# Odd adjacency tiles issued from ScalarE's queue instead of SyncE's

## The chip, the cores and the metric

The kernel runs on the 8 cores of one Trainium2 chip, one of eight batch items on each core. Nothing is exchanged between cores. The time is that of the slowest core, in microseconds (us) of the device. Engines are named as in the profile: PE is TensorE, PEld its weight load, DVE is VectorE, ACT is ScalarE, POOL is GpSimd and SP is SyncE, which here does nothing but issue DMAs.

## The reference, cut to what matters

`x` is [8, 1024, 128] in float32, `adj` a sparse symmetric 0/1 matrix [1024, 1024]. Two graph layers, each with a residual and a layer norm:

```python
def _L0_gnn_ref(x, adj, others_weight, self_weight, att_weight):
    h = x @ others_weight
    u1, u2 = h @ att_weight[:128, 0], h @ att_weight[128:, 0]
    e = u1[:, idx1] + u2[:, idx2]            # idx1, idx2: fixed pairs, [1024, 1024]
    e = jnp.where(e >= 0, e, 0.1 * e)
    att = jax.nn.softmax(jnp.where(adj > 0, e, -9e15), axis=1)
    return jnp.einsum('bik,bkl->bil', att, h) + x @ self_weight

def step(h, _):                              # 5 steps, of the second layer
    m_in = m_out = jnp.einsum('nm,bmd->bnd', adj, h)
    av = jnp.concatenate([m_in, m_out], axis=-1)
    u3 = h @ u3_w.T + u3_b
    z = jax.nn.sigmoid(av @ w3_w.T + w3_b + u3)
    r = jax.nn.sigmoid(av @ w4_w.T + w4_b + u3)
    hv = jnp.tanh(av @ w5_w.T + w5_b + (r * h @ u5_w.T + u5_b))
    return (1.0 - z) * h + z * hv, None

x = _layernorm(x + _L0_gnn_ref(x, adj, ...))
x = _layernorm(x + _L1_gnn_ref(x, adj, adj, ..., 5))
```

## The kernel before, in words

The adjacency matrix is cut into eight tiles (`NT` = 8) of 128 rows by 1024 columns, 512 KB each. A tile is loaded from HBM into `adj_in[:, t, 0:N]`, and each tile has its own semaphore `adj_loaded[t]`. The engines' programs are written out by hand, each in its own block, and meet at semaphores alone; there is no planner.

**SyncE's program.** It issues, in this order: the first part of `head_in` (65 KB), `xT` (the core's own x, turned, 512 KB), the rest of `head_in` (128 KB), and then the eight adjacency tiles (line 268). After these it waits in `turn_low` (line 271) for tile after tile and issues a copy of 256 KB, inside the on-chip memory, of the low half of the tile from `adj_in` to `adjT`. The gate weights (512 KB) and biases are issued after the fourth of these copies. Apart from one store at the end, which ScalarE issues, every DMA of the program is issued by SyncE.

**The first part: products of x.** TensorE multiplies `ones` to keep busy, until `first_loaded` and later `x_loaded` let it make `nwa`, the logits of the rows (line 901), the shared logits (907), `h` (917) and the products with `ws` (931, 936). These products need xT, but no adjacency tile.

**The tile loop.** For each tile t = 0 to 7:
- ScalarE rounds the high half of the tile and sums its degrees: `round_high(t)`, line 439, after `adj_loaded[t]`. Its exponentials are on line 449. `row_logits(0)` (line 427) and `own_logits(0)` come ahead of `round_high(0)`, and are ScalarE's first activations.
- GpSimd marks the absent edges: `mark_absent(t)`, line 306, also after `adj_loaded[t]`. Then it scales `hs` (344) and weighs `g_hi` (351).
- VectorE makes the masked logits and their minimum: `logits(t)`, line 620, after both; then totals, their inverse and `g_lo` (652).
- TensorE adds the tile's part to the output rows: `lower_rows(t)` (line 941) and `upper_rows(t)` (961).

All four take the tiles in the order 0, 1, ..., 7.

**The recurrence.** After a layer norm come five steps of matmuls over `adjT` (line 987) and of the gates (996 to 1057). TensorE waits for the first four low copies (`low_copied[0]`) before the first of these, and for the other four (`low_copied[1]`) before the first that uses them. The last layer norm and four stores end the program.

Of the kernel before, what the change touches and what calls it, by code (L numbers as in the profile page):

```python
# [11 lines left out]
P = 128  # L12
N = 1024
D = 128
NT = N // P
# [16 lines left out]
def build_program(nc):  # L32

    x_turned = nc.dram_tensor("x_turned", [D, N], F32, kind="ExternalInput").ap()
    adj_turned = nc.dram_tensor("adj_turned", [N, N], F32, kind="ExternalInput").ap()
# [5 lines left out]
    with ExitStack() as es:  # L41
        def sb(name, shape, dt=F32):
            return es.enter_context(nc.sbuf_tensor(name, shape, dt))

        def sem(name):
            return es.enter_context(nc.semaphore(name))
# [17 lines left out]
        adj_in = sb("adj_in", [P, NT, PITCH])  # L64
# [58 lines left out]
        adj_loaded = [sem(f"adj_loaded_{t}") for t in range(NT)]  # L123
# [85 lines left out]
        def tiles(u):  # L209
            return slice(u * HT, u * HT + HT)  # L210
# [50 lines left out]
        with nc.Block() as block:  # L261
            @block.sync
            def _(sp):
                sp.dma_start(head_in[:, 0:FIRST], head[:, 0:FIRST]).then_inc(first_loaded, 16)
                sp.dma_start(xT[:], x_turned).then_inc(x_loaded, 16)
                sp.dma_start(head_in[:, FIRST:HEAD], head[:, FIRST:HEAD]).then_inc(head_loaded, 16)
                for t in range(NT):
                    sp.dma_start(adj_in[:, t, 0:N], adj_turned[t * P:(t + 1) * P, :]).then_inc(adj_loaded[t], 16)  # L268
                def turn_low(t):
                    sp.wait_ge(adj_loaded[t], 16)  # L270
                    sp.dma_start(adjT[:, t, 0:H].bitcast(F32), adj_in[:, t, 0:H]).then_inc(low_copied[t // HT], 16)

                for t in range(HT):
                    turn_low(t)
                sp.dma_start(gate_in[:], gate_w).then_inc(gates_loaded, 16)
                sp.dma_start(bias_in[:], gate_b).then_inc(gates_loaded, 16)
                for t in range(HT, NT):
                    turn_low(t)

                sp.wait_ge(vector_norm_ready, QT)  # L280
                sp.dma_start(out[:, HT:HT + QT, :], y[1][:, 0:QT, :]).then_inc(stored, 16)
                sp.wait_ge(first_norm_ready, HT)
                sp.dma_start(out[:, tiles(0), :], y[0]).then_inc(stored, 16)
                sp.wait_ge(vector_norm_ready, HT - 1)
                sp.dma_start(out[:, NT - 2, :], y[1][:, HT - 2, :]).then_inc(stored, 16)
                sp.wait_ge(stored, 64)
# [137 lines left out]
            def _(act):  # L424
                def row_logits(t):
                    act.wait_ge(s_in_psum, t + 1)
                    act.activation(bV[t][:], bV[t][:], ACT.Prelu, scale=ALPHA, alpha=1.0 / ALPHA)\
                       .then_inc(row_logit_ready, 1)

                def own_logits(k):  # L430
                    c = slice(2 * k, 2 * k + 2)
                    act.wait_ge(c_in_psum, k + 1)
                    act.activation(own_logit[:, c], bTiny[k][:, 0:2], ACT.Prelu, scale=ALPHA, alpha=1.0 / ALPHA)\
                       .then_inc(own_logit_ready, 1)
# [11 lines left out]
                def exponentials(t):  # L446
# [2 lines left out]
                    act.activation(prob[:, t, :], nlogit[:, t, :], ACT.Exp, bias=nmax[:, t:t + 1], scale=-1.0,  # L449
                                   accum_out=psum_[:, t:t + 1]).then_inc(prob_ready, 1)  # L450

                row_logits(0)
                own_logits(0)
                act.wait_ge(const_ready, 6)
# [773 lines left out]
```

## Time and profile before

| | |
|---|---|
| median of 3 runs | 120.24 us (119.56 to 121.22) |
| the profiled execution | 119.13 us, span 117.3 us |
| spans of the 8 cores | 116.3 to 117.3 us |
| busy share of the span | PE 93%, PEld 74%, DVE 59%, ACT 56%, POOL 46% |
| SyncE's data queue (q1) | 3456 packets, 8.00 MB |
| ScalarE's data queue (q10) | 144 packets, 0.07 MB |

The span is from the first to the last instruction of the slowest core; the profiled execution's time is 1.8 us longer. All times inside the span are counted from its start. A DMA instruction of SyncE (SPq) is the act of issuing; the transfer goes on by itself, and "to landing" is the time from the start of the issue until the semaphore has its full count. An idle time in square brackets is that of the engine just before the instruction, with what ended it.

### The profile page before, as it was taken

What the parts mean: (1) busy time and instruction counts of PE and PEld (TensorE: products, weight loads), DVE (VectorE), ACT (ScalarE), POOL (GpSimd) and SP (SyncE); (2) the same over time, 40 slices, a digit from 0 to 9 for tenths busy, and PEclk for the clock granted to TensorE, in tenths of its full rate; (3) what the DMA queues carried; (4) which work ended last, traced back from release to release, by engine and by line L of the source; (5) the groups of instructions that cost most, each with busy time, mean ns of one, the idle gap of its engine ahead of it and who ended that gap; (6) DMA issues with size and microseconds to landing.
All of it is one profiled execution on the core that took longest, in us unless ns stands there. A gap on an engine that the chain in (4) does not pass through costs nothing.

```text
span 117.3 us, 1738 instructions; the slowest of 8 cores (116.3 to 117.3 us)
## 1 busy us (share of the span) xinstructions
PE 108.8 (93%) x546; PEld 86.5 (74%) x546; DVE 69.8 (59%) x221; ACT 66.1 (56%) x143; POOL 53.8 (46%) x89
## 2 busy tenths in 40 slices
PE   6999999799999999999999999999999999999900
PEld 6988869587847887887777877778877788785700
DVE  1104989567993379722888426786157962347970
ACT  4018999572765887424767227683247832464970
POOL 3014689689544640970316910439304099536000
PEclk9999999999999999999999999999999999999995
DMA  3899999960000000000000000000000000000005
GB/s 73 185 316 330 327 311 390 398 241 11 0 3 6 0 0 0 0 0 0 0 3 0 6 0 0 0 0 0 0 0 0 6 0 0 0 0 0 0 0 179
DMA packets 3608, 8.16 MB, mean 70 GB/s; under 512 B 528, under 2 KB 1168, under 8 KB 3600
## 3 DMA queue, kind: packets, MB, share of 16 engines
q1 hardware_dynamic: 3456, 8.00, 21.0%
q10 hardware_dynamic: 144, 0.07, 0.2%
q8 instruction: 4, 0.07, 0.2%
q14 instruction: 4, 0.03, 0.1%
HBM read 5.44 MB, written 0.52 MB: 51 GB/s over the span
## 4 chain that ended last, share of the span: by engine, by line
PE 64%; DMA 10%; DVE 7%; POOL 4%; ACT 4%; SPq 4%; issue 3%; POOLq 0%; DVEq 0%
PE bank L987 30%; DMA adj_in<-adj_turned 10%; PE bank L1000 6%; PE bank L996 6%; PE bank L997 6%; PE bank L1057 4%; SPq L268 3%; PE bank L1008 2%; PE bank L1006 2%; PE bank L1015 2%; PE bank L1045 2%; PE bank L1041 2%; PE bank L1040 2%; ACT adj_in L568 2%; PE bank L1050 1%
## 5 line engine op out<-in xcount | busy, mean ns | idle before, releaser
L987 PE MATMUL bank<-adjT,hN_hi 128*128 128x512 f32 x80 | 24.1, 400 | 0.2 <-DVE hN_hi L704 0.2
L987 PE MATMUL bank<-adjT,hN_lo 128*128 128x512 f32 x80 | 23.2, 401 | 0.3 <-DVE hN_lo L709 0.3
L392 POOL TENSOR_TENSOR adj_in<-adj_in,hT 128x512 f32<-128x512 f32 x6 | 7.7, 1289 | 27.2 <-ACT adj_in L522 27.2
L987 PEld LDWEIGHTS bank<-adjT,hN_hi 128*128 128x128 f32 x80 | 14.8, 188 | 4.3 <-issue 0.9
L987 PEld LDWEIGHTS bank<-adjT,hN_lo 128*128 128x128 f32 x80 | 14.5, 188 | 3.8 <-DVE hN_lo L709 0.9
L750 DVE TENSOR_TENSOR m_lo<-bank,m_hi 128x512 fp32r<-128x512 f32 x10 | 6.9, 688 | 11.8 <-ACT m_hi L508 11.8
L508 ACT ACTIVATE m_hi<-bank 128x512 fp32r<-128x512 f32 x10 | 6.0, 600 | 13.1 <-PE bank L987 13.1
L996 PE MATMUL bank<-m_hi,gate_hi 128*128 128x512 f32 x29 | 12.6, 435 | 0.0
L1000 PE MATMUL bank<-m_lo,gate_hi 128*128 128x512 f32 x29 | 11.6, 399 | 0.0
L997 PE MATMUL bank<-m_hi,gate_lo 128*128 128x512 f32 x29 | 11.5, 395 | 0.0
L387 POOL TENSOR_TENSOR hT_lo<-hT,hT_hi 128x512 fp32r<-128x512 f32 x8 | 10.3, 1288 | 0.7
L536 ACT ACTIVATE hN_hi<-bank 128x256 fp32r<-128x256 f32 x16 | 5.7, 384 | 8.3 <-PE bank L1057 8.3
L530 ACT ACTIVATE bank<-bank,bias 128x256 f32<-128x256 f32 x20 | 8.1, 444 | 2.3 <-PE bank L1050 1.6
L773 DVE TENSOR_TENSOR bank<-adj_in,bank 128x256 f32<-128x256 f32 x16 | 6.8, 426 | 4.2 <-ACT bank L530 4.2
L512 ACT ACTIVATE adj_in<-bank,bias 128x512 f32<-128x512 f32 x8 | 5.5, 689 | 6.3 <-PE bank L1000 6.3
L941 PEld LDWEIGHTS bank<-hs,prob 128*128 128x128 f32 x64 | 8.1, 191 | 1.1 <-POOL hs L344 0.8
L941 PE MATMUL bank<-hs,prob 128*128 128x128 f32 x64 | 8.7, 279 | 0.0
L783 DVE TENSOR_TENSOR hN_lo<-bank,hN_hi 128x256 fp32r<-128x256 f32 x16 | 6.0, 418 | 3.7 <-ACT hN_hi L536 3.7
L306 POOL TENSOR_SCALAR absent<-adj_in 128x512 f32<-128x512 f32 x8 | 5.0, 619 | 4.8 <-DMA adj_in<-adj_turned 4.7
L777 DVE TENSOR_TENSOR hT<-adj_in,bank 128x256 f32<-128x256 f32 x16 | 6.7, 421 | 0.5
L517 ACT ACTIVATE adj_in<-bank,bias 128x512 f32<-128x512 f32 x10 | 6.8, 683 | 0.1
L1000 PEld LDWEIGHTS bank<-m_lo,gate_hi 128*128 128x128 f32 x29 | 5.4, 188 | 1.8 <-DVE m_lo L750 0.7
(142 smaller groups left out, 228.7 us busy)
## 6 DMA issues: line engine op xcount, KB each, us to landing
adj_in<-adj_turned SPq DMA_DIRECT2D x8, 512.0 KB, 10.3
adjT<-adj_in SPq DMA_DIRECT2D x8, 256.0 KB, 8.8
xT<-x_turned SPq DMA_DIRECT2D x1, 512.0 KB, 5.2
gate_in<-gate_w SPq DMA_DIRECT2D x1, 512.0 KB, 8.7
out<-adj_in SPq DMA_DIRECT2D x1, 256.0 KB, 2.5
head_in<-head SPq DMA_DIRECT2D x1, 128.0 KB, 5.0
out<-adj_in SPq DMA_DIRECT2D x1, 128.0 KB, 1.9
head_in<-head SPq DMA_DIRECT2D x1, 65.0 KB, 1.8
```

What stands on the lines that cost most here:

```text
L387: pool.tensor_tensor(hT_lo[u][:], src[:], hT_hi[u][:].bitcast(F32), ALU.subtract)\
L392: pool.tensor_tensor(rest[u], rest[u], before(n)[u][:], ALU.mult).then_inc(rest_ready[u], 1)
L517: act.activation(z[u], bG[u][:], ACT.Sigmoid, bias=bias[:, 0:1]).then_inc(z_ready[u], 1)
L530: act.activation(last_step(u, p) if n == STEPS - 1 else turned(u, p), bC[u][:, part(p)], ACT.Tanh, bias=bias[:, 2:3])\
L750: dve.tensor_tensor(m_lo[u][:], bM[u][:], m_hi[u][:].bitcast(F32), ALU.subtract)\
L773: dve.tensor_tensor(turned(u, p), z[u][:, part(p)], turned(u, p), ALU.mult)\
L777: dve.tensor_tensor(hT[u][:, part(p)], rest[u][:, part(p)], turned(u, p), ALU.add)\
L941: i = pe.matmul(y0(q), prob[:, t, q * P:(q + 1) * P], hs[:, t, :], start=False, stop=t == NT - 1, skip_group_check=True)
L987: i = pe.matmul(bM[o][:], part[k][:, q, :], adjT[:, k * HT + q, cols(o)], start=(first and part is parts[0] and q == 0), stop=(last and pa ...
L996: pe.matmul(dst, gate_hi[:, gate, :], hi, start=first, stop=False, skip_group_check=onto)
L997: pe.matmul(dst, gate_lo[:, gate, :], hi, start=False, stop=False, skip_group_check=onto)
L1000: return pe.matmul(dst, gate_hi[:, gate, :], lo, start=False, stop=last, skip_group_check=onto)
```

## The change

SyncE's loop issues only the tiles 0, 2, 4 and 6. The tiles 1, 3, 5 and 7 are issued by ScalarE, at the head of its program, ahead of `row_logits(0)`. The bytes, the places and the semaphores are the same, and so is everything that waits for them.

```diff
@@ SyncE's program
                 sp.dma_start(head_in[:, FIRST:HEAD], head[:, FIRST:HEAD]).then_inc(head_loaded, 16)
-                for t in range(NT):
+                for t in range(0, NT, 2):
                     sp.dma_start(adj_in[:, t, 0:N], adj_turned[t * P:(t + 1) * P, :]).then_inc(adj_loaded[t], 16)
@@ ScalarE's program
+                for t in range(1, NT, 2):
+                    act.dma_start(adj_in[:, t, 0:N], adj_turned[t * P:(t + 1) * P, :]).then_inc(adj_loaded[t], 16)
                 row_logits(0)
                 own_logits(0)
```

## Rows read from the trace of the kernel before

**Rows 1.** The page: busy time of each engine, and the DMA row of the slices.
```profile
PE 108.8 (93%) x546; PEld 86.5 (74%) x546; DVE 69.8 (59%) x221; ACT 66.1 (56%) x143; POOL 53.8 (46%) x89
...
DMA  3899999960000000000000000000000000000005
```

**Rows 2.** The chain of waits, in order of time: start us, us, what.
```profile
5.34 12.04 DMA adj_in<-adj_turned
...
33.09 3.88 PE bank L987 x14
```

**Rows 3.** Timeline of SyncE, single issues: start us, us, engine, line, operation.
```profile
2.12 0.43 SPq L268 DMA_DIRECT2D adj_in<-adj_turned  x1
...
6.05 0.71 SPq L268 DMA_DIRECT2D adj_in<-adj_turned  x1
6.80 0.71 SPq L268 DMA_DIRECT2D adj_in<-adj_turned  x1
...
21.72 0.47 SPq L271 DMA_DIRECT2D adjT<-adj_in  x1
```

**Rows 4.** DMA issues, same four in order: KB each, us to landing.
```profile
adj_in<-adj_turned SPq DMA_DIRECT2D x1, 512.0 KB, 6.8
...
adj_in<-adj_turned SPq DMA_DIRECT2D x1, 512.0 KB, 12.8
adj_in<-adj_turned SPq DMA_DIRECT2D x1, 512.0 KB, 14.9
...
adjT<-adj_in SPq DMA_DIRECT2D x1, 256.0 KB, 6.4
```

**Rows 5.** Windows: stretch, its us, PEclk, DMA share, GB/s.
```profile
1.00:5.00 4.00, 1.00 0.72 129
5.00:9.00 4.00, 1.00 0.98 306
...
18.00:25.00 7.00, 1.00 1.02 388
```

**Rows 6.** Timeline of ScalarE and VectorE, core 0: tiles 0, 2 and 7.
```profile
8.97 0.63 ACT L439 ACTIVATE adjT<-adj_in 128x513 fp32r<-128x513 f32 x1
10.27 0.75 DVE L620 CUSTOM_DVE_ANT_0 nlogit<-bank,absent,nlogit 128x512 f32<-128x512 f32 x1
...
12.26 0.64 ACT L439 ACTIVATE adjT<-adj_in 128x513 fp32r<-128x513 f32 x1
13.56 0.75 DVE L620 CUSTOM_DVE_ANT_0 nlogit<-bank,absent,nlogit 128x512 f32<-128x512 f32 x1
...
21.72 0.63 ACT L439 ACTIVATE adjT<-adj_in 128x513 fp32r<-128x513 f32 x1 [1.09 <-DMA adj_in<-adj_turned]
23.35 0.74 DVE L620 CUSTOM_DVE_ANT_0 nlogit<-bank,absent,nlogit 128x512 f32<-128x512 f32 x1
```

**Rows 7.** Timeline of core 7: logits of tiles 2 and 7, rounding of 4 and 6.
```profile
14.10 0.75 DVE L620 CUSTOM_DVE_ANT_0 nlogit<-bank,absent,nlogit 128x512 f32<-128x512 f32 x1
...
16.45 0.62 ACT L439 ACTIVATE adjT<-adj_in 128x513 fp32r<-128x513 f32 x1
...
19.41 0.62 ACT L439 ACTIVATE adjT<-adj_in 128x513 fp32r<-128x513 f32 x1
...
23.07 0.74 DVE L620 CUSTOM_DVE_ANT_0 nlogit<-bank,absent,nlogit 128x512 f32<-128x512 f32 x1
```

**Rows 8.** Timeline of ScalarE, its first two instructions.
```profile
0.73 1.28 ACT L427 ACT_TABLE_LOAD   x1 [0.73 <-PEq L1223]
7.99 0.58 ACT L427 ACTIVATE bank<-bank 128x512 f32<-128x512 f32 x1 [5.97 <-PE bank L901]
```

**Rows 9.** DMA queues in 17:21 us: packets, MB, share of 16 engines.
```profile
q1 hardware_dynamic: 662, 1.51, 100.9%
q8 instruction: 1, 0.02, 1.5%
```

**Rows 10.** Timeline of TensorE: the first matmul that needs the later low copies.
```profile
33.71 0.47 PE L987 MATMUL bank<-adjT,hN_hi 128*128 128x512 f32 x1
```

**Rows 11.** Windows: us, then busy of PE, PEld, DVE, ACT, POOL; PEclk, DMA share, GB/s.
```profile
109.00:114.90 5.90, 2.31 (x19) 1.92 (x17) 4.75 (x28) 4.60 (x11) 0.00 (x0) 1.00 0.07 22
```

## The prediction

> **What bounds the kernel now.** I read the page's busy line and slices first [rows 1]. TensorE is busy 93% of the span, and the DMA row is nearly full only in slices 2 to 8 of 40, up to some 26 us, so a change of loads can act only there.
>
> The chain of waits says what that stretch hangs on [rows 2]: 12.04 us of waiting for an adjacency load, from SyncE's issues at 5.34 until 17.38 us. From there it runs over ScalarE, GpSimd and VectorE to the recurrence's matmuls at 33.09 us, and no adjacency load stands in it later.
>
> Next, when each load lands. The start of an issue [rows 3] plus its "to landing" [rows 4] gives 2.12 + 6.8 = 8.9 us for tile 0, 6.05 + 12.8 = 18.9 for tile 6 and 6.80 + 14.9 = 21.7 for tile 7. SyncE's queue goes in order: behind 65 + 512 + 128 KB, tile t is complete when 1217 + 512 t KB have gone through. From tile 0 to tile 6 that is 10.0 / 6 = 1.66 us for 512 KB, and I place every other quantity on this line. The DMA engines are full from 5 us on (share 0.98 to 1.02, 306 to 388 GB/s); only before that (0.72, 129 GB/s) is there room [rows 5].
>
> Last, what the tile loop does with these times. On core 0, rounding tile 0 starts at 8.97 us, right behind its landing, and its `logits` on VectorE at 10.27; tile 2 is rounded at 12.26 and its `logits` start 1.30 us later, at 13.56; `logits(7)` starts at 23.35, after ScalarE waited 1.09 us for tile 7 [rows 6]. Core 7 shows the loop without such a wait: from `logits(2)` at 14.10 to `logits(7)` at 23.07 it takes 8.97 us [rows 7]; core 0's own 9.79 holds the 1.09. **So after tile 2 the loop is bound by its engines, at 8.97 us, and the loads decide when tiles 0 and 2 can begin.**
>
> **The change, part by part.**
>
> *Issues.* Four DMA instructions leave SyncE (0.43 to 0.71 us each, [rows 3]), four are added to ScalarE. ScalarE has one table load of 1.28 us at 0.73 and then waits 5.97 us for TensorE's first product [rows 8]. Four issues are 1.7 to 2.8 us and lie inside that wait: cost 0. Issuing earlier gains nothing either: tile 7 was issued at 6.80 and landed 14.9 us later, so it stood in the queue, not at the issuer.
>
> *Sharing.* This is the term that counts. Now the head weights, xT and tile 0 own the engines; with the change, tiles 1, 3, 5 and 7 are offered in a second queue from the start, beside them. The trace shows no two data queues loaded at once, so the share is bounded: 0 (the other queue waits, tile 0 stays at 8.9) to more than half. Nearest is the instruction fetch: a 16 KB packet of queue 8 went through in 17:21 us while q1 held a backlog [rows 9], so a second queue isn't kept until the first is empty. I take equal bytes while both have work. Then:
> - xT is complete at 2 × 577 = 1154 KB, about 8.7 us. TensorE's first product and ScalarE's first activation (7.99, [rows 8]) come about 1.9 us later.
> - tile 0 at 2 × 1217 = 2434 KB: 8.9 + 2.38 × 1.66 = 12.8 us, 3.9 later.
> - tile 2 at 2 × 1729 = 3458 KB: 8.9 + 4.38 × 1.66 = 16.2 us.
> - tile 4 at 2241 + 2048 = 4289 KB: 18.9; tile 6 last, 21.7. Tiles 1, 3, 5 and 7 are all there before tile 4.
>
> The 1.9 us of xT lie beside tile 0's 3.9, as rounding tile 0 now waits for the later of both: cost 0.
>
> *The loop.* By way of tile 2: 16.2 + 1.30 = 17.5 for its `logits`. By way of tile 0: 12.8 + (13.56 - 8.97) = 17.4, nearly the same. Plus 8.97: `logits(7)` at 26.5 instead of 23.35, **+3.1 us**. Tile 4 is wanted 2.35 us after `logits(2)` (rounded at 16.45 against 14.10, [rows 7]), at 19.8, and is there at 18.9; tile 6 is wanted 5.31 us after (19.41), at 22.8, and is there at 21.7. So the tile 7 that is late now becomes a late tile 6 that nobody waits for; this gain is in the sum, as I used 8.97 and not core 0's 9.79.
>
> *The copies to the low halves.* SyncE issues eight of them, and the gate weights, behind waits for the tiles in order. `turn_low(0)` now waits until 12.8 and `turn_low(2)` until 16.2. They stand behind tile 6 in the queue as they stood behind tile 7, and the bytes are the same: the last is issued at 21.72 and lands 6.4 later, at 28.1 [rows 3, 4]. TensorE first needs the second half of them at 33.71 [rows 10], later still after the shift: 0. Without that cover of 5.6 us it would pay the copies' delay.
>
> *After the loop* no wait is for a load, so everything moves by the same 3.1 us. TensorE gets a hole of at most 3.9 - 1.9 = 2.0 us between the products of xT and tile 0's `hs`; in 109:114.9 it was busy 2.31 of 5.90 us at a granted clock of 1.00 (2.4 GHz) [rows 11], so I charge nothing for the clock.
>
> **Sum:** issues 0, xT 0, tiles 0 and 2 +3.1, copies 0, clock 0. Profiled execution: 119.13 + 3.1 = 122.2 us (span 117.3 to 120.4, with the same 1.8 us around it). The median of the runs is 120.24, 1.1 above that execution, so I give **123.3 us**.
>
> **Rivals**, each against 120.24.
>
> *Whole transfers in turn.* The order is then head, tile 1, xT, tile 3, head, tile 5, tile 0: 2753 KB, 8.9 + 3 × 1.66 = 13.9 us. Tile 7 and tile 2 follow: 3777 KB, 17.2. Then 17.2 + 1.30 + 8.97 = 27.5, +4.1 us: 124.4. For it: a queue's transfers are short beside the backlog. Against it: nothing shown. By the Trainium skill (DMA: Bandwidth & Descriptors, "Queues, rings and completion order") a DMA engine goes round the queues that have work and changes only at packet boundaries, a packet being typically some 9 to 17 descriptors; that would be this case, or near it.
>
> *ScalarE joins late, and the hole is filled.* If the table load stays ahead of the issues, they start at 0.73 + 1.28 = 2.0 and their data at about 3.4 us, when some 2.4 × 129 = 310 KB of SyncE's are through [rows 5]. Tile 0 comes at 1217 + 907 KB, 11.8; tile 2 at 1729 + 1419 KB, 15.2; the sum is 25.4, +2.1. The idle share of 0.28 in 1:5 us may be filled as well, up to 1.1 us. With most of it, +1.2: 121.4 us. For it: the table load is ScalarE's first instruction now. Against it: its line is that of the first activation, which comes after the new issues.
>
> *Two queues move more.* The other side. If 1:5 us ran at 306 instead of 129 GB/s and the rest at the 388 that 18:25 shows, 2434 KB would be there at 5 + 1.2 / 0.388 = 8.1, with about 1 us for the slowest engine 9.1; tile 2 at 11.8. The loop begins as now and does not wait for tile 7: 10.27 + 3.29 + 8.97 = 22.5 instead of 23.35, -0.8: 119.4 us. It decides once tile 0 lands before about 9.7 us. Against it: the share is full from 5 us on with one queue. The Trainium skill (same page, "Issuing engines are not separate DMA queues") says that issuing from several engines saves issue time only; the full share agrees.
>
> *Nothing moves.* SyncE's queue is served ahead, tile 0 keeps 8.9: 120.2 us.
>
> **Numbers.** Forecast 0.42, whole transfers 0.18, late or filled 0.22, more throughput 0.08, nothing 0.10. A change of this kernel can be told from none at about 2%, 2.4 us. Slower by that: three quarters of the forecast (3.1 less a filled hole of 0.7 is the edge), nearly all of the whole-transfer case, a fifth of the late case: 0.54. Faster: 0.03, as even that rival gives 0.8 us. Within: 0.43. The range goes from nothing moved (120.0) to whole transfers with 1 us more for a finer interleave, in which all four tiles of ScalarE pass before tile 0 (125.4). The forecast's own range is 122 to 124.5.
>
> **What would show it.** ScalarE's four issues before 4 us; its first activation near 10 us; rounding of tile 0 at 12 to 14 us instead of 8.97, with ScalarE and GpSimd waiting for DMA there; tiles 1, 3 and 5 rounded with no wait; `logits(2)` to `logits(7)` still 8.97 us; the end later by the same amount as `logits(7)`; the last low copy still near 28 us. If tile 0 is rounded before 9.7 us, the forecast is wrong; if it is rounded late and the end doesn't move, the loop was not bound by its engines.

## The result: slower, 125.3 us

The changed kernel takes 125.3 us (median of 4 runs, 124.54 to 125.58) beside 120.06 us for the kernel before (4 runs). The ratio is 1.041, with a 95% interval of 1.036 to 1.046: **slower by 4%, 5.2 us**, where 123.3 was forecast in a range up to 125.4. That is inside the range by 0.1 us, and outside the forecast's own narrower range of 122 to 124.5. The spans of the eight cores are 121.3 to 123.7 us, after 116.3 to 117.3.

The slowest core is now core 7. First its loads, as issued: two timelines (start us, us, engine, line, operation) and, in the second fence of the same view as [rows 4], the us to landing.

```profile
0.75 2.82 ACTq L453 DMA_DIRECT2D adj_in<-adj_turned  x4
3.60 1.28 ACT L427 ACT_TABLE_LOAD   x1 [3.60 <-issue]
...
0.74 0.38 SPq L264 DMA_DIRECT2D head_in<-head  x1
1.17 0.42 SPq L265 DMA_DIRECT2D xT<-x_turned  x1
1.64 0.42 SPq L266 DMA_DIRECT2D head_in<-head  x1
2.10 1.31 SPq L268 DMA_DIRECT2D adj_in<-adj_turned  x1
```

```profile
adj_in<-adj_turned ACTq DMA_DIRECT2D x1, 512.0 KB, 6.3
head_in<-head SPq DMA_DIRECT2D x1, 65.0 KB, 4.5
xT<-x_turned SPq DMA_DIRECT2D x1, 512.0 KB, 9.7
adj_in<-adj_turned ACTq DMA_DIRECT2D x1, 512.0 KB, 10.1
head_in<-head SPq DMA_DIRECT2D x1, 128.0 KB, 11.3
adj_in<-adj_turned SPq DMA_DIRECT2D x1, 512.0 KB, 14.2
```

ScalarE issues tile 1 at 0.75, and the table load does come behind the four issues. Tile 1 lands at 0.75 + 6.3 = 7.1 us, xT at 1.17 + 9.7 = 10.9, tile 3 at 11.3, the second head load at 1.64 + 11.3 = 12.9, and tile 0 at 2.10 + 14.2 = 16.3. The other landings, read in the same way, are tile 5 at 13.8, tile 7 at 18.2, tile 2 at 19.2, tile 4 at 20.5 and tile 6 at 21.8. That is one transfer from each queue in turn, the order of the rival. On core 0 of the kernel before, its slowest, xT landed at 6.4 and tile 0 at 8.9.

The loop on core 7, timelines of ScalarE and VectorE as in [rows 6]: the rounding of tile 0, then `logits` of the tiles 0, 2 and 7.

```profile
16.34 0.63 ACT L439 ACTIVATE adjT<-adj_in 128x513 fp32r<-128x513 f32 x1 [1.66 <-DMA adj_in<-adj_turned]
...
17.64 0.75 DVE L622 CUSTOM_DVE_ANT_0 nlogit<-bank,absent,nlogit 128x512 f32<-128x512 f32 x1
...
20.53 0.75 DVE L622 CUSTOM_DVE_ANT_0 nlogit<-bank,absent,nlogit 128x512 f32<-128x512 f32 x1
...
29.50 0.74 DVE L622 CUSTOM_DVE_ANT_0 nlogit<-bank,absent,nlogit 128x512 f32<-128x512 f32 x1
```

From tile 2 to tile 7 it takes 29.50 - 20.53 = 8.97 us, to the hundredth what [rows 7] show of before. `logits(7)` comes 6.15 us later than the 23.35 of [rows 6], and the span is 123.7 - 117.3 = 6.4 us longer. So the loss arises before the loop's third tile. After the loop this core loses 0.9 us more: the first matmul of the recurrence is at 36.40, 6.90 us behind `logits(7)`, and was at 29.36, 6.01 behind it. Of these 7.0 us, 0.6 come back in the 87 us that follow; 0.3 of them are a wait for VectorE's `hN_lo` (0.28 us at 33.09), which core 0 of before had and this core does not have. The 0.9 come from TensorE. Its products of xT on core 7 (before, those of line 901 took 1.07 us, and all together 7.4 us on this core):

```profile
6.31 4.05 PE L892 MATMUL bank<-ones 128*128 128x128 f32 x18
10.91 2.07 PE L903 MATMUL bank<-xT,nwa 128*128 128x512 f32 x2 [0.55 <-DMA xT<-x_turned]
12.78 1.70 PE L909 MATMUL bank<-nwa,xT 128*128 128x1 f32 x8
...
22.62 1.02 PE L938 MATMUL bank<-xT,ws 128*128 128x512 f32 x2
```

The first of them take twice as long, and all together 12.7 us, from 10.91 to 23.64. Two cores have such products all through, 5 and 7. On core 5 the windows (columns as in [rows 11]) show the granted clock near 0.50, that is 1.2 GHz; TensorE had stood idle most of the stretch before, waiting for xT:

```profile
9.00:10.90 1.90, 0.19 (x1) 0.19 (x2) 0.00 (x0) 0.00 (x0) 0.00 (x0) 1.00 1.01 296
10.90:15.00 4.10, 4.10 (x16) 3.23 (x16) 0.00 (x0) 0.76 (x2) 0.41 (x1) 0.53 0.98 305
```

Core 7's windows do not show it:

```profile
10.90:15.00 4.10, 4.09 (x13) 3.05 (x14) 0.00 (x0) 0.75 (x2) 0.41 (x1) 1.00 1.02 309
```

The trace of core 7 holds no record of the clock before 22.19 us, and the view prints 1.00 where there is none. There the lower clock is concluded from the times of the matmuls: 2.06 us for line 903 at 17.75, as on core 5 at 17.18, and full speed again in the products behind 22 us.

So the profile offers two causes, the late tile 0 and the late and slow products of xT. On core 7, and likewise on core 5, the chain of waits names the second alone:

```profile
1.17 9.69 DMA xT<-x_turned
10.91 2.07 PE bank L903 x2
12.98 1.50 PE bank L909 x8
```

On core 2 (span 123.3 us, nearly as long) the products of line 903 take 1.17 us and the chain begins with 14.32 us of waiting for an adjacency tile. The experiments had to tell how much each weighs.

### The profile page after: what moved, and what is told of

Same layout as the page of the kernel before. It is cut to its first block, busy times and chain, and to the rows that moved or that the text cites. A ratio compares the mean times of both kernels' runs of the same rounds, so it can differ in the third digit from the quotient of the medians.

```text
span 123.7 us, 1738 instructions; the slowest of 8 cores (121.3 to 123.7 us)
## 1 busy us (share of the span) xinstructions
PE 114.5 (93%) x546; PEld 91.9 (74%) x546; DVE 69.4 (56%) x221; ACT 65.7 (53%) x143; POOL 53.8 (43%) x89
## 4 chain that ended last, share of the span: by engine, by line
PE 84%; DMA 8%; DVE 3%; ACT 2%; issue 0%; SPq 0%; DVEq 0%
PE bank L989 31%; DMA xT<-x_turned 8%; PE bank L943 6%; PE bank L1002 5%; PE bank L998 5%; PE bank L999 5%; PE bank L963 4%; PE bank L1059 3%; PE bank L903 3%; PE bank L919 3%; PE bank L909 2%; PE bank L1010 2%; PE bank L1017 2%; PE bank L1008 2%; PE bank L1047 2%; PE bank L1042 1%
## 5 line engine op out<-in xcount | busy, mean ns | idle before, releaser
L989 PEld LDWEIGHTS bank<-adjT,hN_lo 128*128 128x128 f32 x80 | 14.5, 188 | 3.4 <-DVE hN_lo L711 0.6
L1002 PE MATMUL bank<-m_lo,gate_hi 128*128 128x512 f32 x29 | 11.6, 401 | 0.0
L387 POOL TENSOR_TENSOR hT_lo<-hT,hT_hi 128x512 fp32r<-128x512 f32 x8 | 10.3, 1293 | 0.7
L514 ACT ACTIVATE adj_in<-bank,bias 128x512 f32<-128x512 f32 x8 | 5.5, 689 | 6.3 <-PE bank L1002 6.3
L892 PE MATMUL bank<-ones 128*128 128x128 f32 x30 | 7.0, 426 | 1.0 <-POOL ones L290 1.0
L607 DVE TENSOR_SCALAR c_absent<-deg 128x1 f32<-128x1 f32 x8 | 1.2, 149 | 11.0 <-ACT adjT L439 11.0
L892 PEld LDWEIGHTS bank<-ones 128*128 128x128 f32 x30 | 6.6, 332 | 1.0 <-POOL ones L290 1.0
## 6 DMA issues: line engine op xcount, KB each, us to landing
head_in<-head SPq DMA_DIRECT2D x1, 128.0 KB, 11.3
```

The costliest lines, as they stand in the source:

```text
L387: pool.tensor_tensor(hT_lo[u][:], src[:], hT_hi[u][:].bitcast(F32), ALU.subtract)\
L892: pe.matmul(place[:, 0:P], ones[:], ones[:], start=True, stop=True)
L989: i = pe.matmul(bM[o][:], part[k][:, q, :], adjT[:, k * HT + q, cols(o)], start=(first and part is parts[0] and q == 0), stop=(last and pa ...
L1002: return pe.matmul(dst, gate_hi[:, gate, :], lo, start=False, stop=last, skip_group_check=onto)
```

## The experiments

The ratios are to the kernel before in runs beside each, with their 95% intervals. Landings and waits are those of the profiled execution.

### Is it the order, or the second queue?

**e1_one_queue** issues everything from SyncE, in the order in which the changed kernel landed it.

```diff
+                tile(1)
                 sp.dma_start(xT[:], x_turned).then_inc(x_loaded, 16)
+                tile(3)
                 sp.dma_start(head_in[:, FIRST:HEAD], head[:, FIRST:HEAD]).then_inc(head_loaded, 16)
-                for t in range(NT):
+                for t in (5, 0, 7, 2, 4, 6):
```

> All loads from SyncE's queue alone, but issued in the order in which the changed kernel landed them: head, tile 1, xT, tile 3, head, tiles 5, 0, 7, 2, 4, 6. Theory 'order' (the change costs only because tile 0 and xT come later in line): tile 0 lands at 13.9 to 15 us, the time is 124 to 125.3 us. Theory 'two queues' (two queues loaded at once are slower by themselves, and the order is a small part): under 122 us. Theory 'clock' (TensorE's late products at the lower clock are the main part): near 125 only if xT lands as late as in the changed kernel and some cores show products of about 2 us; else under 123.

Measured: 124.68 us, ratio 1.039 (1.033 to 1.045), against 1.041 for the change. On its slowest core:

```profile
15.34 0.63 ACT L444 ACTIVATE adjT<-adj_in 128x513 fp32r<-128x513 f32 x1 [4.35 <-DMA adj_in<-adj_turned]
```

One queue in that order gives the loss; the difference between the two ratios is within their intervals. Tile 0 landed at 13.6 to 15.4 us over the cores, 14.5 on the mean, against 14.4 to 16.4 and a mean of 15.3 with two queues. The runs below agree: means of 14.2 and 14.5 with one queue (e12_one_queue_again, e11_x_ahead), 15.5 with two (e4_warm). So in the same order a second queue brings tile 0 some 0.9 us later on the mean of the cores. The times of the slowest core are too close to show what that costs.

**e2_swap** gives tiles 0, 2, 4 and 6 to ScalarE instead.

```diff
-                for t in range(0, NT, 2):   # SyncE
+                for t in range(1, NT, 2):
-                for t in range(1, NT, 2):   # ScalarE
+                for t in range(0, NT, 2):
```

> The changed kernel with the parity swapped: tiles 0, 2, 4, 6 from ScalarE, 1, 3, 5, 7 from SyncE. Theory 'order', whole transfers in turn: tile 0 lands first of all tiles, near 6 us, xT as late as in the changed kernel (9 to 11 us), and tile 1 takes tile 0's old place at 14 to 16 us. The loop then starts early and stands at tile 1: logits(1) near 17, logits(2) to logits(7) again 8.97 us, the time 1 to 2 us under the changed kernel, 123 to 124.5. If only tile 0 mattered: 120 to 121. If the late xT and TensorE's clock are the main part: no change against the changed kernel, 125.

Measured: 124.27 us, ratio 1.035 (1.027 to 1.042). Tile 0 landed at 4.4 to 7.4 us, before xT (9.1 to 11.0), and tile 1 at 14.4 to 16.7. What that does differs between cores. On cores 1, 2 and 3 the loop stood at tile 1 instead, for 2.1 to 3.3 us. On the slowest core, core 7, it waited only 0.18 us there: its first product came at 10.38, so tile 0 was rounded at 13.19 though it had landed at 7.4, and slow products put the recurrence 7.88 us behind `logits(7)` instead of 6.0. There the late xT and the slow products cost, not tile 1 alone. So an early tile 0 does not help while tile 1 and xT are late. That it is faster than the change at all (1 us was expected) is not shown, as the intervals overlap.

**e3_tile7** sends tile 7 alone through ScalarE.

```diff
-                for t in range(0, NT, 2):   # SyncE
+                for t in range(NT - 1):
-                for t in range(1, NT, 2):   # ScalarE
+                for t in range(NT - 1, NT):
```

> Only tile 7 is issued from ScalarE, the other seven from SyncE in order. Whole transfers in turn: tile 7, the last one needed, lands first; xT comes behind it as in the changed kernel (one 512 KB transfer ahead of it), but tile 0 is only one place later than before, 1729 KB, 10.6 us on my line and up to 12 if the second queue also delays the start. The time is 1.7 to 3 us over before: 122 to 123. Equal bytes by turns within a transfer would give the same for tile 0 but xT no later than 8.7 us. If the late xT is what costs in the changed kernel: as slow as it, 125.

Measured: 121.92 us, ratio 1.015 (1.009 to 1.021), at the lower edge of what was expected, but not for the reason given on the slowest core. There (core 6) tile 0 had landed at 11.4 us and was rounded at 13.35 without a wait:

```profile
12.45 0.58 ACT L427 ACTIVATE bank<-bank 128x512 f32<-128x512 f32 x1 [9.99 <-PE bank L903]
13.35 0.63 ACT L439 ACTIVATE adjT<-adj_in 128x513 fp32r<-128x513 f32 x1
```

ScalarE waited for TensorE's first product, which came at 11.01 us. xT had landed at 8.7, but the first head load, late at 6.1, held up the idle matmuls that stand ahead of the products. So here the late head load sets the loop's start: what is free beside a tile 0 of 16 us is not free beside one of 11.

### Do xT and the clock cost anything?

**e11_x_ahead** keeps one queue and tile 0 at the same 2753 KB, but moves both head loads and xT back ahead of every tile. **e12_one_queue_again** is e1's kernel beside it.

```diff
-                for t in range(NT):
+                for t in (1, 3, 5, 0, 7, 2, 4, 6):
```

> One queue as in e1_one_queue, with tile 0 at the same place (2753 KB), but both head loads and xT ahead of every tile, as before: order head, xT, head, tiles 1, 3, 5, 0, 7, 2, 4, 6. It takes the late xT away and leaves the late tile 0. If a late xT is free beside tile 0, as in my sum: the same time as e1_one_queue beside it, within 0.5 us, tile 0 at 13.6 to 15.4 us. If the late xT costs (products at the lower clock, a later start): 1 us or more faster than e1_one_queue. By my arithmetic on before, 17.2 + 1.30 + 8.97 = 27.5 for logits(7), 4.1 us over before.

> The kernel of e1_one_queue once more, beside e11_x_ahead on the same chip, so that the two differ in the place of xT and the second head load alone: 1.03 to 1.045 of before.

Measured: 124.72 us, ratio 1.042 (1.032 to 1.052), and 124.17 us, ratio 1.035 (1.028 to 1.043). xT in time, at 5.8 to 7.3 us, gives nothing back: on all eight cores of both kernels the rounding of tile 0 still waits for its load, 4.3 to 6.1 us in e11_x_ahead and 2.3 to 4.6 in e12_one_queue_again. On core 7 of e11_x_ahead ScalarE is ready at 9 us and waits for tile 0:

```profile
8.01 0.58 ACT L427 ACTIVATE bank<-bank 128x512 f32<-128x512 f32 x1 [5.99 <-PE bank L901]
8.84 0.17 ACT L433 ACTIVATE own_logit<-bank 128x2 f32<-128x2 f32 x1 [0.24 <-PE bank L907]
14.51 0.63 ACT L439 ACTIVATE adjT<-adj_in 128x513 fp32r<-128x513 f32 x1 [5.50 <-DMA adj_in<-adj_turned]
```

**e4_warm** is the change, with more idle matmuls over `ones` to keep TensorE at work until xT lands.

```diff
-                warm_up(6)
+                warm_up(11)
-                warm_up(9)
+                warm_up(15)
```

> The changed kernel with longer stretches of TensorE's idle matmuls over ones, 11 and 15 instead of 6 and 9, so that TensorE has work until xT lands. Theory 'clock': the products of xT take 1.07 us instead of up to 2.07 on every core, and the time falls by 1.5 us or more. Theory 'order': the products are fast on every core too, but the loop still waits for tile 0 at 14.4 to 16.4 us on its slowest core, and the time falls by less than 1 us, 124.3 to 125.3.

Measured: 126.08 us, ratio 1.048 (1.039 to 1.057), so no gain where up to 1 us was expected; that it is slower than the change is not shown, as the intervals overlap. The first products are fast on every core (1.07 to 1.17 us), and on every core the recurrence begins 6.00 us behind `logits(7)` again, so the 0.9 us of the changed kernel's core 7 were those of the slow products. The slowest core, core 2, waits for tile 0, and 0.7 us more for tile 2:

```profile
10.43 1.17 PE L903 MATMUL bank<-xT,nwa 128*128 128x512 f32 x2 [0.62 <-DMA xT<-x_turned]
...
16.45 0.63 ACT L439 ACTIVATE adjT<-adj_in 128x513 fp32r<-128x513 f32 x1 [3.81 <-DMA adj_in<-adj_turned]
```

**e8_no_warm** asks what slow products cost when the loads are those of before.

```diff
-                warm_up(6)
+                warm_up(1)
-                warm_up(9)
+                warm_up(0)
```

> Before, with one idle matmul in place of the six and none in place of the nine: the loads are those of before, but TensorE stands idle until xT lands. Theory 'clock': the products of xT take about 2.05 us instead of 1.07, the whole of them 12 to 13 us instead of 7.3, and tile 0's hs waits for them: 3 to 5 us slower than before. If the late products lie beside other work, as in my sum: under 1 us.

Measured: 123.17 us, ratio 1.023 (1.017 to 1.029): 2.8 us, just below the 3 to 5 expected. On its slowest core, core 3:

```profile
7.40 2.07 PE L901 MATMUL bank<-xT,nwa 128*128 128x512 f32 x2 [3.31 <-DMA xT<-x_turned]
```

The traces hold no clock record here before 16.2 to 19.1 us, so it is again from these durations that I conclude the lower clock. Slow products have a real price in this kernel, where tile 0 comes at 9 us: tile 0 is rounded later, and the recurrence begins 7.1 to 7.9 us behind `logits(7)` instead of 6.0. In the changed kernel most of this lies beside the wait for tile 0; only the cores 5 and 7 show it in the chain (6.38 and 6.90 us instead of 6.0).

### When may the second queue join?

**e5_after_x**: ScalarE waits for xT before it issues its four tiles.

```diff
+                act.wait_ge(x_loaded, 16)
                 for t in range(1, NT, 2):
```

> The changed kernel, but ScalarE waits for xT before it issues the tiles 1, 3, 5 and 7. Theory 'order' (what costs is what is ahead of xT and tile 0 in line): xT lands at 6.4 us as before, tile 0 at 9 to 10.5 us; ScalarE's four issues (1.7 to 3 us) now delay its first activation from 8.0 to about 9.5 us, and the time is 0.5 to 2 us over before, 120.5 to 122. If two queues cost by themselves, tile 0 would still land past 12 us and the time stay near 124.

Measured: 124.31 us, ratio 1.033 (1.027 to 1.039). The time is near the 124 of 'two queues', but not for its reason. xT came at 6.1 to 7.5 us and tile 0 at 8.5 to 10.4, as 'order' says, but now tile 1 is late, which neither said. On core 0, the timeline has the issue of tile 1 and its rounding, and the DMA issues the us to its landing:

```profile
7.17 0.38 ACTq L454 DMA_DIRECT2D adj_in<-adj_turned  x1
...
17.27 0.63 ACT L439 ACTIVATE adjT<-adj_in 128x513 fp32r<-128x513 f32 x1 [4.76 <-DMA adj_in<-adj_turned]
```

```profile
adj_in<-adj_turned ACTq DMA_DIRECT2D x1, 512.0 KB, 10.1
```

Tile 1 was alone in its queue at 7.17 us and landed at 17.3, behind the tiles 0 (10.2), 2 (11.6) and 4 (13.9). If transfers went strictly in turn from the moment of issue, it would have come behind tile 0.

**e9_tile7_late** makes a clean case of that: tile 7 alone on ScalarE, issued after xT.

```diff
+                act.wait_ge(x_loaded, 16)
                 for t in range(NT - 1, NT):
```

> Only tile 7 from ScalarE, as in e3_tile7, but issued after xT has landed, some 6.5 to 7.5 us, when SyncE has issued all the other seven. If the two queues are served in turn by whole transfers, tile 7 lands as one of the next two or three transfers, before 13 us, and every tile from 1 on is one place later. If transfers go by the time of their issue, over both queues, tile 7 lands last or nearly, near 20 us, as before; the time is then 0 to 1 us over before, as ScalarE's first activation comes 0.5 us later (issue and table load behind the wait).

Measured: 121.27 us, ratio 1.010 (1.004 to 1.016). Issue and us to landing of tile 7, core 1:

```profile
6.44 0.38 ACTq L454 DMA_DIRECT2D adj_in<-adj_turned  x1
```

```profile
adj_in<-adj_turned ACTq DMA_DIRECT2D x1, 512.0 KB, 8.8
```

It landed at 6.44 + 8.8 = 15.2 us, between tile 2 (13.0) and tile 4 (18.1), beside tile 3 (15.4). SyncE had issued all seven of its tiles by 6.5 us. Neither statement of the expectation holds: tile 7 did not wait for all that was issued before it, and it did not get the next turn. It landed behind three to four 512 KB transfers, and passed the rest.

**e10_after_first** lets ScalarE join early, after the first head load.

```diff
+                act.wait_ge(first_loaded, 16)
                 for t in range(1, NT, 2):
```

> The changed kernel, but ScalarE waits for the first head load (2.6 us), so that SyncE has issued xT, the second head load, tile 0 and nearly tile 2 when ScalarE issues its first. By time of issue: xT lands at 6.4 to 7.5 us and tile 0 at 8.9 to 10.5, as before; tile 1 comes behind tile 2, at 12 to 14 us, and the time is 0.5 to 2 us over before, 120.5 to 122. In turn by whole transfers: tile 1 lands ahead of tile 0, tile 0 at 10.5 to 12.5, the time 122 to 124.

Measured: 121.09 us, ratio 1.008 (1.004 to 1.012). xT landed at 6.5 to 7.5 us, tile 0 at 8.9 to 10.2, tile 1 at 12.4 to 13.7, about with tile 2. ScalarE on the profiled core, core 5: tile 0, then tile 1.

```profile
10.25 0.63 ACT L439 ACTIVATE adjT<-adj_in 128x513 fp32r<-128x513 f32 x1 [0.55 <-DMA adj_in<-adj_turned]
13.34 0.63 ACT L439 ACTIVATE adjT<-adj_in 128x513 fp32r<-128x513 f32 x1 [1.88 <-DMA adj_in<-adj_turned]
```

Same two queues, same tiles on each, and ScalarE's first issue some 2.5 us later (3.29 us on this core): most of the 4% is gone. The wait at tile 1, 1.2 to 2.5 us over the cores, is what is left to see.

### Can the loads be put better than before?

**e6_head_on_act** gives ScalarE the two small head loads and lets SyncE begin with xT.

```diff
-                sp.dma_start(head_in[:, 0:FIRST], head[:, 0:FIRST]).then_inc(first_loaded, 16)
-                sp.dma_start(head_in[:, FIRST:HEAD], head[:, FIRST:HEAD]).then_inc(head_loaded, 16)
+                act.dma_start(...)   # both, ahead of row_logits(0)
```

> Before, but ScalarE issues the two small head loads (65 and 128 KB), and SyncE begins with xT; all tiles in order from SyncE. Theory 'order': two small transfers in the second queue cost xT and tile 0 nothing, since they were ahead of them before too, and xT's issue comes 0.44 us earlier: between no change and 0.5 us faster, 119.4 to 120. If a second queue costs by itself: slower by 1 us or more, with xT past 7.5 us.

Measured: 123.39 us, ratio 1.026 (1.022 to 1.030). The 65 KB, started beside 512 KB, landed at 4.6 to 7.8 us instead of 2.6 to 2.9. On the slowest core, core 3, it then holds up TensorE in a way that xT's own time doesn't show:

```profile
0.99 2.93 PE L890 MATMUL bank<-ones 128*128 128x128 f32 x12 [0.99 <-POOL ones L288]
8.34 0.80 PE L895 MATMUL bank<-natt,head_in 128*128 128x130 f32 x2 [4.41 <-DVE natt L595]
8.93 3.84 PE L890 MATMUL bank<-ones 128*128 128x128 f32 x18
12.61 1.06 PE L901 MATMUL bank<-xT,nwa 128*128 128x512 f32 x2
```

The second stretch of idle matmuls stands in program order behind the first head load. It starts late and, after a pause of 4.41 us, takes 3.84 us instead of the 2.9 of before; the first product comes at 12.61 us although xT was there at 7.7.

**e7_tile0_ahead** issues tile 0 ahead of the second head load, all from SyncE.

```diff
+                sp.dma_start(adj_in[:, 0, 0:N], adj_turned[0:P, :]).then_inc(adj_loaded[0], 16)
                 sp.dma_start(head_in[:, FIRST:HEAD], head[:, FIRST:HEAD]).then_inc(head_loaded, 16)
-                for t in range(NT):
+                for t in range(1, NT):
```

> Before, with tile 0 issued ahead of the second head load, all from SyncE. Theory 'order': tile 0 lands 128 KB earlier, 0.4 us, and the head load 512 KB later, near 8.9 us, where TensorE wants it at 8.64: within 0.5 us of before. If the first rounding of tile 0 alone set the loop, 0.4 us faster.

Measured: 119.92 us, ratio 0.998 (0.995 to 1.002), no difference. No version tried beats the kernel before.

## Why the time lay within the range, and where the sum missed

**Issues, 0: as forecast.** The four issues are done at 3.57 us, and ScalarE has nothing to do until the first product.

**Sharing: the step that failed.** I took equal bytes from both queues and put tile 0 at 12.8 us; it came at 16.3 on the slowest core. Two parts. The order is the one of whole transfers in turn, which puts tile 0 at 2753 KB, 13.9 us on my line, 1.1 later; I had this as a rival at 0.18 and against it only that nothing showed it. The other 2.4 us are not in the order. The line came from core 0 of before, where tile 0 landed at 8.9; the eight cores had 8.3 to 10.3, 9.3 on the mean, which is 0.4. With one queue in the changed order the mean is 14.5 (e1_one_queue), near the line so moved, 14.3. With two queues it is 15.3, 0.9 more; and core 7 lies another 0.9 above that mean. The bytes are not fewer: in 1:9 us the eight cores move 1.70 MB each on average before and 1.71 MB after. Why two queues bring the same transfer 0.9 us later was not tried.

By the Trainium skill (DMA: Bandwidth & Descriptors, "Queues, rings and completion order") an engine goes on to the next queue after a packet. The changed kernel's landings, whole transfers in turn, agree with that where both queues start together. Where the second starts late, e9_tile7_late measured something else: three to four 512 KB transfers landed first.

**xT, 0: right for this kernel, and shown** by e11_x_ahead, which gives back nothing. Its size was wrong (TensorE's first product came at 10.91 instead of 6.88, 4.0 us later, not 1.9), and the reason that it is free holds only while tile 0 is later still: on the slowest cores of e3_tile7 and e6_head_on_act the first product is what binds, held up by the head load.

**The loop, 8.97 us from tile 2 to tile 7: right**, on core 7 to the hundredth. Of the two ways to `logits(2)`, tile 0's was the later one, 16.34 + 4.19 = 20.53. By way of tile 2 it is 19.21 + 1.30 = 20.51, so the two came together, as forecast, only 3 us later. The late tile 6 (21.8) was hidden, as forecast.

**Copies to the low halves, 0: right.** The last lands at 29.5 us, TensorE's need moved to about 40.

**Clock, 0: a miss in the mechanism, small in the sum.** I counted one hole, of 2.0 us, behind the products, and took [rows 11] as a sign that it is free; but that row ends where the granted clock fell, and the next 2.4 us of the same trace read 0.50. The hole that mattered is ahead of them, where TensorE waits for the first head load (1.80 us on core 7) and for xT; I had not asked what the head load would do. On cores 5 and 7 the products were then slow (on core 5 at a granted clock near 0.50), and on core 7 that cost the 0.9 us behind `logits(7)`. e4_warm took the slow products away without any gain, since other cores wait for tile 0 as long or longer.

Together, on core 7: the forecast's way by tile 0 gave 17.4 + 8.97 - 23.35 = 3.0 us. With 1.1 for the order, 2.4 for the rest of tile 0's delay, and - 0.4 as that way is 4.19 us and not 4.59, `logits(7)` comes 6.1 us later, against 6.15 measured. 0.9 for the slow products make it 7.0 at the recurrence, and 6.4 in the span. The median moved by 5.2, less than the one profiled execution, as the execution of before was 0.9 us under its median and that of the change 0.2 above. So 125.3 lies within the range by 0.1 us, and that is luck: the upper end stood for a finer interleave in which all four tiles of ScalarE pass before tile 0, and tile 7 came behind it.

## What to carry to other kernels

Before loads are split over two issuing engines, write down the landing order as one transfer from each queue in turn, and look up what the first consumer needs: the first queue's second entry comes behind one transfer of the second queue, its third behind two, and so on until that queue is empty. If the DMA engines are full, a second queue brings no bandwidth, only another order, and here tile 0 came 0.9 us later than in the same order on one queue; keep what the first stage needs in front in one queue, and let the other queue join when those loads are already issued. Ask of every small load that it might delay who stands behind it, and what TensorE does meanwhile.

## What the runs showed of the hardware

- Two queues loaded at once moved no more than one: 1.71 against 1.70 MB in 1:9 us. In the same order, tile 0 landed at 15.3 and 15.5 us on the mean of the cores with two queues, and at 14.2 to 14.5 with one.
- Issued at the same time (0.74 and 0.75 us) as a 512 KB transfer of the other queue, a 65 KB load took until 4.1 to 5.3 us instead of 2.6 to 2.9, though little was ahead of it.
- A transfer issued into an empty second queue while the first has a backlog lands 8.4 to 10.1 us later over the cores of e5_after_x and e9_tile7_late, behind three to four transfers of 512 KB issued before it, and ahead of the rest. What holds it that long was not tried.
- TensorE's products of xT (line 903, at 17.18 on core 5) took 2.06 us at a granted clock of 0.50 (1.2 GHz), after it had stood idle for xT, and 1.07 us (line 901) in the kernel before at 1.00 (2.4 GHz). Products as slow cost 2.8 us with the loads unchanged (e8_no_warm).
- A granted clock of 1.00 in a window proves nothing at the head of these traces: on core 7 of the change it is printed beside matmuls of 2.07 us, as the first clock record comes at 22.19 us.
